# Mamba block and routed FFN on one core: fourth tile by GpSimd's products, exponentials ahead, head and tail reordered

## The edit

Seven things are done at once.

1. Token tile 3 of each slot: GpSimd multiplies `h` of that tile by C, broadcast over partitions in `c_bc`, into `z`; TensorE transposes `z` straight into the accumulating bank `pY`. The transposition of tile 3 into `pH` and ScalarE's scaling into `q` are gone. At the end of a section ScalarE copies `pY` to `y`, and TensorE transposes it for the gate, as it does for the other tiles. `pH`'s banks now alternate over three tiles a slot.
2. In every section but the last, four exponentials (the third and fourth channel tile of slot 10, the first two of slot 11) are issued in a row just ahead of the silu steps and written to SBUF (`hn`, `hnT`) in place of PSUM.
3. The head: channel tiles 2 and 3 of the convolution run on VectorE instead of TensorE; the relu of dt, the sum and the product `du` of the first section run on VectorE; the steps `yd` and `res` of the first section move behind the scan's start; the second section's x is loaded at once; VectorE's `modulation` moves from position 12 to 22; small loads move from the SP queue to the ACT queue.
4. The tail's order: the output projection of the last sequence's piece 3 comes first, ahead of the up projection of the piece before.
5. The expert's weights are loaded under two semaphores, one for each matrix.
6. `h2T` and `r2T` signal separately; `r_T` shares `h2T`'s place.
7. ScalarE's table reload behind `silu_g` is left to some sections only.

```diff
+            def scale_tile(j):
+                gp.wait_ge(s_scan, KI * (j + 1))
+                gp.wait_ge(s_c[j // 2 % 2], 16 * (j // 4 + 1))
+                wait(gp, s_bt, j - ZB + 1)
+                gp.tensor_tensor(z[:, j % ZB, :, :], h[:, j % HB, :, LA * P:],
+                                 c_bc[:, j // 2 % 2, j % 2:j % 2 + 1, :].to_broadcast((P, KI, P)), ALU.mult).then_inc(s_z, 1)
...
                     if i + 1 < SLOTS and p in (0, 2):
                         product(i + 1, p // 2)
+                    if p == 1 and i > 0:
+                        scale_tile(i - 1)
...
-                act.wait_ge(s_hT, JT * j + LA + 1)
-                wait(act, s_bt, j - QB + 1)
-                nc.scalar.activation(q[:, j % QB, :], pH[LA % 2][:, :], ACT.Copy,
-                                     scale=C_t[:, S % 2, LA, n:n + 1]).then_inc(s_qa, 1)
+            def take_y(S):
+                act.wait_ge(s_bt, NS * (S + 1))
+                act.wait_ge(s_yT, JT * S + 1)
+                nc.scalar.copy(y[:, S % 2, 0, :], pY[:, :]).then_inc(s_yz, 1)
...
+        def exp_place(i, dt):
+            S, e = i // NS, KI * (i % NS) + dt - AHEAD
+            if S == NSEC - 1 or not 0 <= e < 4:
+                return pA[dt % 2][:, :]
+            return (hn if e < 2 else hnT)[:, :, :].rearrange("p a c -> p (a c)")[:, e % 2 * TL:(e % 2 + 1) * TL]
...
+                    if i // NS < NSEC - 1 and at == -1:
+                        for e in range(4):
+                            exp(i // NS * NS + (AHEAD + e) // KI, (AHEAD + e) % KI)
...
             def scan_part(i, p):
                 S, n = i // NS, i % NS
-                if 0 <= i - 1 < SLOTS:
+                if S > 0 and n == 2 and p == 0:
+                    turn_y(S - 1, LA)
+                if S < NSEC and n == 2 and p == 0:
+                    begin_y(S)
+                if p == 0 and 0 <= i - 2 < SLOTS:
+                    turn_z(i - 2)
+                if 0 <= i - 1 < SLOTS and p < NV:
                     turn(i - 1, p)
...
-                if p == 1 and 0 <= i - 2 < SLOTS:
-                    turn_back(i - 2)
...
-    yd0=36, yd0_out=36, yd1=36, yd1_out=37, yd2=37, yd2_out=37,
-    res0=38, res0b=38, res0_out=39, res1=38, res1b=38, res1_out=39, res2=39, res2b=39, res2_out=40, res3=40, res3b=40,
-    res3_out=41, silu_g=64 + 41,
+    yd0=64, yd0_out=64 + 1, yd1=64 + 1, yd1_out=64 + 2, yd2=64 + 2, yd2_out=64 + 3,
+    res0=64 + 3, res0b=64 + 3, res0_out=64 + 4, res1=64 + 4, res1b=64 + 4, res1_out=64 + 5, res2=64 + 5, res2b=64 + 5,
+    res2_out=64 + 6, res3=64 + 6, res3b=64 + 6, res3_out=64 + 7, silu_g=64 + 41,
...
+                if step in ("vconv2", "vconv3"):
+                    for tap in range(KC):
+                        src, w = xpre[:, kk, tap:tap + TL], cw_c[:, kk, tap:tap + 1]
+                        if tap == 0:
+                            ins = nc.vector.tensor_scalar(xs[:, kk, :], src, w, None, ALU.mult)
+                        else:
+                            dve.wait_ge(s_vch, (KC - 1) * (kk - 2) + tap)
+                            ins = nc.vector.scalar_tensor_tensor(xs[:, kk, :], src, w, xs[:, kk, :], ALU.mult, ALU.add)
...
-                if pos == HEAD_POS["move"] + 1:
+                if pos == 22:
                     modulation()
...
-    order = steps(up + " gelu", 2, 2) + steps("oproj oproja oprojb oprojc", 3, 3) + steps("down downa downb downc down_out", 2, 2)
-    order += steps("x1 x1_rs", 3, 3) + steps("oproj oproja oprojb oprojc", 3, 2) + steps("xh xhT xhT_out", 3, 3)
+    order = steps(oproj + " x1 x1_rs", 3, 3) + steps(up + " gelu", 2, 2) + steps("xh", 3, 3) + steps(oproj, 3, 2)
+    order += steps("xhT xhT_out sel0 sel0_out sel1 sel1_out", 3, 3) + steps("down downa downb downc", 2, 2)
```

More of the change, by code:

```diff
@@ L25 @@
 NM = 8
-HB, QB = 3, 2
+HB, ZB = 3, 2
 NV = 3
@@ L385, in pre @@
                     sp.wait_ge(s_hx, k + 1)
[L386 to L392, removed]
+                    sp.dma_start(hx_d[k * TL:(k + 1) * TL, :].rearrange("(j p) d -> p j d", p=P), x_of(k)).then_inc(s_hxd, 16)
+                    if k + 1 < NSEC and (k + 1) % 2 == 0:
+                        b = (k + 1) // 2
+                        sp.dma_start(pre_row[:, :], mods_d[b:b + 1, 0:3 * D].to_broadcast((P, 3 * D))).then_inc(s_prow, 16)
+                    if 0 < k < NSEC - 1:
                         sp.wait_ge(s_hxd, 16 * (k + 1))
@@ L442, in load_expert @@
                 e = sp.value_load(sel_i[0:1, 0:1], min_val=0, max_val=NE - 1)
[L443 to L446, removed]
+                wait(sp, s_upo, 8 * b)
+                sp.dma_start(w_1[:, :, :], W1[ds(e, 1), :, :].rearrange("e (k p) f -> p (e k) f", p=P)).then_inc(s_e1, 16)
+                sp.dma_start(b1_c[:, :], b1[ds(e, 1), :].rearrange("e (k p) -> p (e k)", p=P)).then_inc(s_e1, 16)
+                wait(sp, s_dno, 4 * b)
+                sp.dma_start(w_2[:, :, :], W2[ds(e, 1), :, :].rearrange("e (k p) f -> p (e k) f", p=P)).then_inc(s_e2, 16)
+                sp.dma_start(b2_c[:, :], b2[ds(e, 1), :].rearrange("e (k p) -> p (e k)", p=P)).then_inc(s_e2, 16)
             def store(piece):
@@ L508, in product @@
                     gp.wait_ge(s_b[i // 2 % 2], 16 * (i // 4 + 1))
-                    wait(gp, s_hT, JT * (i - HB + 1))
+                    wait(gp, s_hT, NV * (i - HB + 1))
+                    wait(gp, s_z, i - HB + 1)
                     old = i - HB
@@ L529, in pre @@
                     gp.wait_ge(s_hxm, k + 1)
-                    gp.tensor_tensor(x_t[:, :, :], x_t[:, :, :], hm[:, :, :], ALU.add).then_inc(s_hx, 1)
+                    gp.tensor_tensor(x_of(k), x_of(k), hm[:, :, :], ALU.add).then_inc(s_hx, 1)
                 for u in range(2):
                     two = slice(2 * u, 2 * u + 2)
-                    if step == f"delta{u}":
+                    if k > 0 and step == f"delta{u}":
                         gp.wait_ge(s_lp, 4 * k + 2 * u + 2)
@@ L536, in pre @@
                                          ).then_inc(s_dl, 1)
-                    if step == f"du{u}":
+                    if k > 0 and step == f"du{u}":
                         gp.wait_ge(s_dl, 2 * k + u + 1)
@@ L565, in _ @@
             for pos in range(64):
-                if pos == 3:
-                    gp.wait_ge(s_cw, 32)
-                    for kk in range(KI):
+                if pos in (3, 9):
+                    if pos == 3:
+                        gp.wait_ge(s_cw, 32)
+                    for kk in (0, 1) if pos == 3 else (2, 3):
                         for tap in range(KC):
-                            gp.tensor_scalar(diag_w[:, kk, tap, :], ident[:, :], cw_c[:, kk, tap:tap + 1], None, ALU.mult)
-                        last = gp.tensor_scalar(diag_D[:, kk, :], ident[:, :], D_c[:, kk:kk + 1], None, ALU.mult)
+                            last = gp.tensor_scalar(diag_w[:, kk, tap, :], ident[:, :], cw_c[:, kk, tap:tap + 1], None,
+                                                    ALU.mult)
+                    if pos == 9:
+                        for kk in range(KI):
+                            last = gp.tensor_scalar(diag_D[:, kk, :], ident[:, :], D_c[:, kk:kk + 1], None, ALU.mult)
                     last.then_inc(s_dgw, 1)
@@ L600, in fetch_b, with fetch_c @@
                               ).then_inc(s_b[f % 2], 16)
+            def fetch_c(f):
+                i = 2 * f
+                if i % NS == 0:
+                    act.wait_ge(s_brow, 32 * (i // NS + 1))
+                wait(act, s_z, i - 2)
+                act.dma_start(c_bc[:, f % 2, :, :], crow_d[None, i // NS, i % NS:i % NS + 2, :].to_broadcast((P, 2, P))
+                              ).then_inc(s_c[f % 2], 16)
             def exp(i, dt):
@@ L627, in scan_part @@
                 if i < SLOTS:
-                    exp(i, p)
+                    at = KI * (i % NS) + p - AHEAD
+                    if i // NS == NSEC - 1 or not 0 <= at < 4:
+                        exp(i, p)
+                    if i // NS < NSEC - 1 and at == -1:
+                        for e in range(4):
+                            exp(i // NS * NS + (AHEAD + e) // KI, (AHEAD + e) % KI)
                     if p == 1 and i % 2 == 1 and 2 <= (i + 3) // 2 < SLOTS // 2:
                         fetch_b((i + 3) // 2)
-                if p == 0 and 0 <= i - 2 < SLOTS:
-                    scale_tile(i - 2)
+                    if p == 1 and i % 2 == 1 and (i + 1) // 2 < SLOTS // 2:
+                        fetch_c((i + 1) // 2)
                 if p == 1 and 0 <= i - 1 < SLOTS:
                     keep_last(i - 1)
+                if p == 2 and i >= NS and i % NS == 1:
+                    take_y(i // NS - 1)
             def pre(step, k):
@@ L687, in pre @@
                     act.wait_ge(s_pp, filled(k, b))
+                    wait(act, s_scan, 64 * (k - 1) + AHEAD + 2)
                     nc.scalar.copy(dr, bank_of(k, b)[:, :]).then_inc(s_ppf, 1)
@@ L694, in pre @@
                     wait(act, s_yv, NV * NS * (k - 1))
```

(77 more changed lines are left out.)

199 lines of the change are left out of this document (104 added, 95 removed).

## The program it belongs to

```python
mod = (silu(c) @ wmod).reshape(4, 6, 1, -1)            # sa, ca, ga, sb, cb, gb
h = layernorm(x) * (1 + ca) + sa
xr = (layernorm(h) * norm_w + norm_b) @ in_proj_w      # -> xs, res
xs = silu(causal_conv4(xs) + conv_b)
dr, B, C = split(xs @ x_proj_w)                        # 128, 16, 16
delta = softplus(dr @ dt_proj_w + dt_proj_b)
# scan over tokens, for each channel d and state n:
#   h = exp(delta * A) * h + delta * B * xs ;  y = sum_n h * C
y = (y + xs * D_param) * silu(res)
x = x + ga * (y @ out_proj_w + h)
h = layernorm(x) * (1 + cb) + sb
e = argmax(softmax(gelu(h[-1] @ Wp1 + bp1) @ Wp2 + bp2))
r = gelu(h @ W1[e] + b1[e]) @ W2[e] + b2[e]
x = x + gb * (h + 0.3 * (r @ Wo + bo))
```

## The kernel as it stood

| | before |
|---|---|
| median of 3 runs | 1317.7 us (1315.97 to 1318.41) |
| the profiled execution's own time | 1313.41 us |
| its span | 1311.6 us |
| granted TensorE clock, mean | 0.887 |
| PE busy | 1005.8 us, 77% |
| DVE busy | 1008.5 us, 77% |
| ACT busy | 764.4 us, 58% |
| POOL busy | 775.1 us, 59% |
| chain that ended last | PE 43%, DVE 17%, issue 13%, POOL 12%, ACT 11% |
| first scan starts | 81.6 us |
| VectorE busy, 240 to 390 us | 140.83 of 150 us |
| VectorE busy, 690 to 840 us | 118.39 of 150 us |
| VectorE busy, 1240 to 1312 us | 10.16 of 72 us |

### One profiled run, no edit

One profiled execution on the slowest core, in us unless ns is written; L12 is line 12 of the kernel. 1 busy time (PEld: TensorE's weight loads), 2 busy tenths in 40 slices (PEclk: granted clock), 3 DMA queues, 4 the chain that ended last, 5 costly groups with the idle time before them and its releaser, 6 DMA issues.

```text
span 1311.6 us, 14721 instructions
## 1 busy us (share of the span) xinstructions
PE 1005.8 (77%) x4776; PEld 683.8 (52%) x4776; DVE 1008.5 (77%) x1326; ACT 764.4 (58%) x1241; POOL 775.1 (59%) x438
## 2 busy tenths in 40 slices
PE   5836965797688786988788696897779776767768
PEld 1314534554554465654565465653665455656657
DVE  5048988998998678896888778896798658998710
ACT  1424675557556665666666666465766566556442
POOL 4266759765874478663966368673876449576100
PEclk8967997899698797997899797997899887978879
DMA  4112110300032021300140221210121221410010
GB/s 120 38 48 61 49 51 32 111 33 33 33 133 81 24 82 64 97 33 18 40 141 32 73 74 56 100 61 17 41 105 41 72 70 47 146 61 24 1 41 32
DMA packets 55358, 79.39 MB, mean 61 GB/s; under 512 B 14570, under 2 KB 43118, under 8 KB 54254
## 3 DMA queue, kind: packets, MB, share of 16 engines
q1 hardware_dynamic: 46066, 44.89, 10.7%
q10 hardware_dynamic: 9216, 33.56, 7.4%
HBM read 62.42 MB, written 16.02 MB: 60 GB/s over the span
## 4 chain that ended last, share of the span: by engine, by line
PE 43%; DVE 17%; issue 13%; POOL 12%; ACT 11%; DMA 2%; SPq 1%; ACTq 0%; DVEq 0%; POOLq 0%
PE pH L1021 10%; DVE y L842 7%; POOL h L514 7%; DVE h L832 6%; PE pp L1103 5%; PE pp L1090 4%; PE pq L1172 4%; PE pp L1118 4%; POOL delta L535 2%; PE pq L1160 2%; PE pY L1029 2%; PE pq L1209 2%; POOL du L539 2%; PE pp L1133 2%; ACT L591 2%
## 5 line engine op out<-in xcount | busy, mean ns | idle before, releaser
L514 POOL TENSOR_TENSOR h<-du,b_bc 128x1024 f32<-128x1024 f32 x256 | 599.9, 2362 | 359.6 <-PE pH L1021 237.0
L1021 PE MATMUL pH<-ident,h 128*128 128x128 f32 x2048 | 351.3, 302 | 214.9 <-DVE y L842 199.3
L1021 PEld LDWEIGHTS pH<-ident,h 128*128 128x128 f32 x2048 | 265.9, 154 | 380.4 <-DVE y L842 214.6
L607 ACT ACTIVATE pA<-delta,A_c 128x512 f32<-128x512 f32 x512 | 351.1, 692 | 189.6 <-DVE h L832 186.6
L832 DVE TENSOR_TENSOR_SCAN h<-pA,h 128x512 f32<-128x512 f32 x256 | 307.8, 1211 | 142.3 <-ACT pA L607 88.5
L832 DVE TENSOR_TENSOR_SCAN h<-pA,carry,h 128x512 f32<-128x512 f32 x256 | 322.7, 1271 | 49.0 <-ACT pA L607 48.8
L842 DVE SCALAR_TENSOR_TENSOR y<-pH,C_t,y 128x512 f32<-128x512 f32 x384 | 278.9, 727 | 29.8 <-PE pH L1021 29.6
L617 ACT ACTIVATE q<-pH,C_t 128x512 f32<-128x512 f32 x128 | 87.7, 685 | 152.3 <-PE pH L1021 152.3
L1090 PE MATMUL pp<-hnT,w_in 128*128 128x512 f32 x248 | 127.3, 602 | 15.3 <-ACT hnT L645 10.8
L1103 PE MATMUL pp<-xpre,diag_w 128*128 128x512 f32 x240 | 121.2, 611 | 0.0
L1029 PE MATMUL pY<-ident,q 128*128 128x128 f32 x512 | 84.4, 292 | 0.0
(11 more groups left out here) (196 smaller groups left out, 1140.0 us busy)
## 6 DMA issues: line engine op xcount, KB each, us to landing
b_bc<-brow_d ACTq DMA_DIRECT2D x64, 512.0 KB, 3.7
yg_d<-yg_s SPq DMA_DIRECT2D x7, 1024.0 KB, 3.9
yg_c<-yg_d SPq DMA_DIRECT2D x12, 512.0 KB, 5.3
x_t<-in_L_attn_x SPq DMA_DIRECT2D x8, 512.0 KB, 4.8
hx_d<-x_t SPq DMA_DIRECT2D x8, 512.0 KB, 3.1
w<-in_L_ffn_W SPq DMA_DIRECT2D x8, 512.0 KB, 4.0
hx_c<-hx_d SPq DMA_DIRECT2D x12, 256.0 KB, 5.4
out<-x SPq DMA_DIRECT2D x12, 256.0 KB, 2.2
```

The lines of the kernel that those rows point to most:

```text
L514: gp.tensor_tensor(h[:, i % HB, two, :], du[:, S % 2, two, :], b_bc[:, i // 2 % 2, i % 2:i % 2 + 1, :].to_broadcast((P, 2, TL)), ALU.mult) ...
L607: nc.scalar.activation(pA[dt % 2][:, :], delta[:, S % 2, dt, :], ACT.Exp, scale=A_c[:, dt, n:n + 1]).then_inc(s_dA, 1)
L1021: last = nc.tensor.transpose(pH[lt % 2][:, dt * P:(dt + 1) * P], h[:, j % HB, dt, lt * P:(lt + 1) * P], ident[:, :])
```

## On the chip

The kernel now needs 4.3% less time.

| | before | after |
|---|---|---|
| median | 1318.06 us | 1261.51 us |
| range | 1315.97 to 1319.42, 4 runs | 1258.35 to 1265.35, 4 runs |
| ratio | | 0.9572 (95%: 0.9544 to 0.96) |
| span of the profiled execution | 1311.6 us | 1263.6 us |
| first scan starts | 81.6 us | 64.0 us |

The change made the kernel 4.3% faster, 56.5 us. The forecast was 1250 us with 1215 to 1284: the right side, 11.5 us too low. The spans differ by 48.0 us: 17.6 in the head, 25.4 in the scans, 5.0 in the tail.

A forecast was written before the change was run, and what follows sets the result against it. VectorE's own work sets the floor of the scan's ring; taking work off TensorE and ScalarE in the later sections shortens it. 1317.7 - 28 - 35 - 15 - 5 + 15 = about 1250 us, 8 times in 10 between 1215 and 1284.

The forecast's parts named there:

- a ring: In the scan, four engines in fixed order; VectorE is fullest, busy 140.83 of 150 us early, later 118.39, when others hold it.
- Tile 3's relief: Four transpositions fewer on TensorE in each of 128 slots, 0.44 us on the chain, 56 us in all; half counted, 28 us.
- ScalarE's freedom and the exponentials ahead: ScalarE loses 87.7 us of scaling and its wait for TensorE; with four exponentials ahead of silu, 35 us saved.
- A quarter of VectorE's wait: In the later scan sections VectorE waits 137.3 us for exponentials; a quarter of that, 35 us, was taken as saved.
- GpSimd's new product, forecast to cost 15 us: 128 products, 151 us, mostly in GpSimd's idle time; two at the end of each of seven sections paid, some 15 us.
- The head, forecast 15 us: Before the scan: res projections 8.6 us, half the first two convolution banks' time 3.4, yd copies and later modulation some 3.
- the tail, 5 us: After the last scan, the tail's new order saves about 5 us.
- The strongest way to be slower: GpSimd's product delays the next slot's second `du * B` half: 1.2 us per slot, 151 us, about 1385 us; any slowdown 0.07.

## Review

### Why the prediction was right on the side and 11.5 us too low

**The main cause.** The kernel is 56.5 us faster by two gains of like size. The head, the tail and the smaller changes alone give 31.0 us: with both tile 3's old way (ScalarE scales it, in place of GpSimd) and the old exponentials (all written to PSUM in their old places) put back, the kernel took 1286.57 us, beside 1317.59 us for the kernel before. The other 25.1 us come from the scans, where VectorE stands less for exponentials: 71.6 us, and 132.3 us with both put back. That gain would be about twice as large if GpSimd's new product cost nothing: with the product cut to one column the kernel took 1235.5 us, 26.0 us less.

**Why the sum came out so near.** It was off by 11.5 us, but three of its parts were off by as much each. It took 28 + 35 = 63 us for tile 3 and the exponentials; the kernel with both put back and the one with the product cut to one column differ by 51.1 us. It took 15 us for the product, which cost 26.0, and 15 + 5 = 20 us for head and tail, which with the smaller changes gave 31.0. The last offsets one of the other two, and this was luck.

**What bounds the kernel.** The prediction said that VectorE is the fullest member of a ring and that TensorE and ScalarE hold it back in the later sections. This held. In the scans' stretch VectorE's idle time fell from 174.0 to 117.0 us, and TensorE's share of the chain that ended last fell from 43% to 33%. GpSimd's wait for TensorE fell from 237.0 to 92.2 us, but that shows less than it seems to: with the new product cut to one column it was 182.2 us, so the product fills time in which GpSimd had waited.

**Tile 3's relief.** The prediction took 28 us for the transpositions that leave TensorE, and booked ScalarE's freedom from scaling under the next term. The runs don't part the two. Tile 3's new way as a whole, with GpSimd multiplying by C, was worth 6.8 us net (the old way put back alone: 1268.32 us) and its product cost 26.0 us, so 32.8 us gross, ScalarE's freedom included. That freedom counts: tile 3's new way alone, with no exponentials ahead, took VectorE's wait for exponentials from 132.3 to 81.9 us. So the 28 us for TensorE alone stay unshown. The granted TensorE clock was 0.87 to 0.88 with the new way and 0.89 to 0.91 with the old one put back; what this difference costs stays open.

**ScalarE's freedom and the exponentials ahead, forecast 35 us.** Together with the 28 us above this is 11.9 us too high. Four exponentials of a section ahead of the silu steps bring 18.3 us to a kernel with tile 3's old way (1286.57 to 1268.32) and 11.0 us to one with its new way (1272.49 to 1261.51). A quarter of VectorE's wait was a guess, and the terms were summed as if each shortened its own wait; tile 3's new way and the exponentials ahead shorten the same one, by 7.3 us in common. The early exponentials also lie in SBUF, and 28 scans that read them took 45.1 us, where 28 from PSUM take 34.6; the prediction put this at nothing.

**GpSimd's new product, forecast to cost 15 us.** This is the step that failed: it cost 26.0 us, and a little more, as 0.20 us of a product are left in each slot of the kernel that shows it. The prediction counted two products on the chain at each section's end and took all the others to be hidden in GpSimd's idle time. It looked at GpSimd's time alone. With the product cut to one column VectorE worked 17.7 us less in the scans' stretch and idled 10.2 us less. The `hm` operations, part of a layer norm and with two full operands in SBUF, took 36.7 us with the product, 28.2 with it cut to one column, and 19.6 both before and with tile 3's old way put back. So the new way lengthens them by 17.1 us, 8.5 us of it by the product; the other 8.6 us most likely by the shifted times at which GpSimd computes `du * B`. The scans from SBUF took 45.1 us with the product and 37.3 with it cut, but 45.3 with no such product at all; there it is `du * B` that counts, and when it runs. VectorE's work in the stretch grew by 31.6 us in all against the kernel before. How much of the 10.2 us of idle time lies at the sections' ends was not tried apart.

**The head, forecast 15 us, and the tail, 5 us.** By the traces both are near: the first scan starts 17.6 us sooner, and the tail is 5.0 us shorter. With the two other parts put back the kernel was 31.0 us faster than before by the medians; its trace, against that of before, shows 27.1 us: 16.6 in the head, 7.7 in the tail, 2.8 in the scans. In the head the prediction took half of the 6.87 us of 16 convolution matmuls; all 16 left the chain, and 4.40 us, mostly of ScalarE's steps, stand in their place until TensorE goes on. That the `yd` and `res` steps behind the scan's start would be paid back in the first section was not said: the first section grew from 140.4 to 143.6 us, and to 145.5 us with the two other parts put back.

The tail's length goes with the granted clock in it: 80.3 us at 0.91 before, 75.3 at 0.95 after, 72.6 at 1.00 with the two other parts put back. The prediction gave no working for its 5 us. With the tail's old order put back alone, TensorE stood for 2.00 us ahead of 16 matmuls, which then took 6.56 us, at first at the lower clock, in place of 3.47: the tail is 4.0 us longer in that trace. The medians, 1263.22 and 1261.51 us, are too near to settle it.

**The strongest way to be slower.** That GpSimd's new product `z`, ahead of the second half of the next du * B, would stretch every slot by 1.2 us did not happen. With z moved behind both halves the ratio was 0.9586 beside 0.9572: the same. VectorE then waited 29.6 us less for exponentials, but 20.1 us more for transposed tiles, and its `hm` operations and scans from SBUF took 11.0 us more. So the place of the product does matter in the waits, and one effect offsets the other.

The Trainium skill, page "SBUF — State Buffer", section "Who interferes with whom", says that a VectorE instruction with two SBUF inputs contends with a GpSimd instruction that reads SBUF, and one with at most one SBUF input outside the two-port modes does not. This case agrees: the scans whose exponential lies in PSUM take 1.21 us (without carry) before and after, though GpSimd grew from 740.6 to 915.8 us of work in the stretch, while the same scan with the exponential in SBUF took up to 3.30 us. Whether the wait is for the whole of the other instruction, as the page says too, no run here was made to show.

### What to carry to other kernels

Idle time of GpSimd doesn't make work moved there free: count which VectorE operations beside it read two operands from SBUF, and price the move by those too, also by those that GpSimd's older work will meet once it runs at other times. Where engines issue in a fixed order, two changes that each shorten the same engine's wait don't add up; undo them singly and together before either is given a number. An instruction that only scales what another engine hands over costs its engine the wait as well as its own time: ScalarE's 87.7 us of scaling came with 152.3 us of standing.

### What the runs showed of the hardware that was not expected

VectorE's instructions with two full SBUF operands stretch while GpSimd works: `hm` from 0.47 to as much as 2.67 us. The scans with one operand in PSUM do not: none of the 484 in the kernel after took over 1.29 us. The same four `hm` operations, 128 x 256 float32, in the kernel before, where GpSimd stands idle for all but their first 0.95 us:

```profile
168.25 2.42 DVE L882 SCALAR_TENSOR_TENSOR hm<-x_t,mv_p,pre_row 128x256 f32<-128x256 f32 x4
```

and at the same place of the kernel after, beside two of GpSimd's products:

```profile
152.76 4.84 POOL L531 TENSOR_TENSOR h<-du,b_bc 128x1024 f32<-128x1024 f32 x2
...
153.65 5.04 DVE L947 SCALAR_TENSOR_TENSOR hm<-x_t,mv_p,pre_row 128x256 f32<-128x256 f32 x4
```

In the kernel before the four begin at 168.25 us, and a GpSimd product ends at 169.19 us; over all 32 the median of one was 0.47 us and the longest 2.56 us. The profile shows such waiting as busy time of VectorE, so the page shows a fuller engine (77% to 83%), not a wait.

The reverse is seen as well. GpSimd's product for z, half as large as the 2.36 us product, took 1.30 us on average, and 1.79 us beside two scans from SBUF, which are stretched themselves:

```profile
165.56 3.36 DVE L902 TENSOR_TENSOR_SCAN h<-hnT,h 128x512 f32<-128x512 f32 x2
...
166.05 1.79 POOL L540 TENSOR_TENSOR z<-h,c_bc 128x512 f32<-128x512 f32 x1
```

A copy of 12 columns with one input, in SBUF, stretched too: `xpre`, four times, took 0.61 us on average before and 1.07 us after.

TensorE's clock fell where TensorE stood still, and the next matmuls paid: the same 16 matmuls took 6.42 and 6.56 us behind standing times of 5.03 and 3.07 us, with the granted clock at 0.50 for their first 4 us, and 3.47 us in the kernel after, at 1.00.
